# Third layer's sum in turns of two steps, with the wait for each landing taken out of GpSimd's loop

## The edit

TensorE and VectorE take the seven unrolled steps in turns of 2, 2, 1, 1 and 1: in a turn, first the gathers and scatters of its steps, then its ordered sums. GpSimd no longer waits for its own DMAs inside the loop. Before a turn it waits until the turn two back has been summed, then issues the DMAs of the turn's steps as their indices are staged. The ordered sum has two places of 128 columns in its PSUM bank, by even and odd step. VectorE adds the sums of the turn before, then selects for the steps of its own turn. ScalarE's code stays as it is.

```diff
+
+
             forward_setup()
             sums = psum[:, 0:3, :].rearrange("p b c -> p (b c)")
             rowsP = [psum[:, 3 + r, 0:FH * P] for r in range(4)]
+            TURNS = ((0, 1), (2, 3), (4,), (5,), (6,))
+            assert FU == 7
+
             def nat_bank(u):
-                return psum[:, 7, 0:WIN]
+                return psum[:, 7, u % FU % 2 * WIN:(u % FU % 2 + 1) * WIN]
             def nat_slot(u):
                 return nat_sel[2 if u == FU - 1 else u % 2]
@@ -1331,15 +1336,18 @@
                 def _(pool):
                     with pool.Fori(0, FG) as q:
                         with pool.Fori(0, AW // FU) as it:
-                            for u in range(FU):
-                                pool.wait_ge(sem("staged"), q * AW + it * FU + (u + 1))
+                            for i, turn in enumerate(TURNS):
+                                pool.wait_ge(sem("natsum"), q * AW + it * FU + (turn[0] + 7 - len(TURNS[i - 1])))
                                 pool.sem_inc(sem("issued"), 1)
-                                for k in range(FK):
-                                    pool.indirect_dma_start(
-                                        out=nat_rows[u][:, k, :], out_offset=None, in_=table,
-                                        in_offset=bass.IndirectOffsetOnAxis(ap=nat_idx[u][:, k:k + 1], axis=0)
-                                    ).then_inc(sem(f"g{u}"), 16)
-                                pool.wait_ge(sem(f"g{u}"), q * (AW // FU * 16 * FK) + it * (16 * FK) + 16 * FK)
+                                for u in turn:
+                                    pool.wait_ge(sem("staged"), q * AW + it * FU + (u + 1))
+                                    pool.sem_inc(sem("issued"), 1)
+                                    for k in range(FK):
+                                        pool.indirect_dma_start(
+                                            out=nat_rows[u][:, k, :], out_offset=None, in_=table,
+                                            in_offset=bass.IndirectOffsetOnAxis(ap=nat_idx[u][:, k:k + 1],
+                                                                                axis=0)
+                                        ).then_inc(sem(f"g{u}"), 16)
                     for u in range(FU):
                         pool.wait_ge(sem(f"g{u}"), FN // FU * 16 * FK)
                     pool.dma_reset(range(sem("g0").num, sem("g6").num + 1))
@@ -1375,10 +1383,10 @@
                                 wT[:, bass.ds(n * FK + k, 1)], ALU.is_equal, ALU.mult)
                         ins.then_inc(sem("selected"), 1)
 
-                    def add_before(n, u):
+                    def add_before(n, u, behind=0):
 
                         b = dve.value_load(base_i[0:1, bass.ds(n, 1)], min_val=0, max_val=N)
-                        dve.wait_ge(sem("natsum"), n + 7)
+                        dve.wait_ge(sem("natsum"), n + (7 + behind))
                         dve.wait_ge(sem("added"), n + 1)
                         win = acc[:, bass.ds(b, WIN)]
                         nc.vector.tensor_tensor(win, win, nat_bank((u - 1) % FU), ALU.add
@@ -1387,20 +1395,21 @@
                     c = Chain(dve, "dve")
                     nc.vector.memset(zeros_f, 0.0).then_inc(sem("sent"), 1)
                     dve.sem_inc(sem("added"), 1)
-                    for u in range(3):
+                    for u in range(2):
                         for h in range(2):
                             to_slots(0, 0, u, h)
-                    select(0, 0)
                     with dve.Fori(0, FG) as q:
                         with dve.Fori(0, AW // FU) as it:
-                            for u in range(FU):
-                                n = q * AW + it * FU + u
-                                for h in range(2):
-                                    to_nodes(q, it, u, h)
-                                for h in range(2):
-                                    to_slots(q, it, u + 3, h)
-                                add_before(n, u)
-                                select(n + 1, (u + 1) % FU)
+                            for i, turn in enumerate(TURNS):
+                                for u in turn:
+                                    for h in range(2):
+                                        to_slots(q, it, u + 2, h)
+                                        to_nodes(q, it, u, h)
+                                behind = len(TURNS[i - 1]) - 1
+                                for u in range(turn[0] - behind, turn[0] + 1):
+                                    add_before(q * AW + it * FU + u, u, turn[0] - u)
+                                for u in turn:
+                                    select(q * AW + it * FU + u, u)
                         dve.wait_ge(sem("closed"), q + 1)
                         dve.wait_ge(sem("added"), q * AW + (AW + 1))
                         c.loop(q, FB - 1)
@@ -1470,9 +1479,10 @@
                                                     to_dst[r][:, i, :], start=False, stop=False)
                         last.then_inc(sem("scat"), 1)
 
-                    def in_order(n, u, landed):
+                    def in_order(n, u, place, landed):
+
                         pe.wait_ge(sem("selected"), n + 1)
-                        pe.wait_ge(sem("added"), n + 2)
+                        pe.wait_ge(sem("added"), n + (2 - place))
                         pe.wait_ge(sem(f"g{u}"), landed)
                         for k in range(FK):
                             last = nc.tensor.matmul(nat_bank(u), nat_rows[u][:, k, :], nat_slot(u)[:, k, :],
@@ -1498,13 +1508,14 @@
                         pe.wait_ge(sem("sent"), q + 1)
                         clear(True)
                         with pe.Fori(0, AW // FU) as it:
-                            for u in range(FU):
-                                n = q * AW + it * FU + u
-                                gather(q, it, u + 2, 0)
-                                scatter(q, it, u, 0)
-                                gather(q, it, u + 2, 1)
-                                scatter(q, it, u, 1)
-                                in_order(n, u, q * (AW // FU * 16 * FK) + it * (16 * FK) + 16 * FK)
+                            for turn in TURNS:
+                                for u in turn:
+                                    for h in range(2):
+                                        gather(q, it, u + 2, h)
+                                        scatter(q, it, u, h)
+                                for place, u in enumerate(turn):
+                                    in_order(q * AW + it * FU + u, u, place,
+                                             q * (AW // FU * 16 * FK) + it * (16 * FK) + 16 * FK)
                         clear(False)
             fence()
```

## The computation

```python
h = logmap0(x)                     # a factor for each row
h = h @ W + b                      # 128 x 128
msgs = edge_w[:, None] * h[edge_src]
h = jax.ops.segment_sum(msgs, edge_dst, num_segments=N)   # <- here
h = relu(expmap0(relu(h)))
```

## Baseline

| | |
|---|---|
| median of 3 runs | 11288.38 us (11277.62 to 11296.56) |
| profiled execution, its own time | 11311.14 us |
| span of the profile | 11309.0 us |
| mean granted TensorE clock | 0.779 |
| ordered sum's matmuls (L1478) run | from 6821.0 to 8609.2 us of the span |
| TensorE, whole span | 7751.9 us busy (69%) |
| VectorE, whole span | 6254.7 us busy (55%) |
| GpSimd, whole span | 6079.2 us busy (54%) |

### Profiler output for the unedited kernel

The page is one execution under the profiler, slowest core; times in us unless marked ns, Lnnn a source line. Parts: engine busy times, 40 slices in busy tenths (PEclk is TensorE's granted clock), DMA queues, the critical chain, the costliest instruction groups (busy, mean ns, idle before and its releaser), DMA issues. The chain is left out here.

```text
span 11309.0 us, 275511 instructions
## 1 busy us (share of the span) xinstructions
PE 7751.9 (69%) x88315; PEld 6906.9 (61%) x88351; DVE 6254.7 (55%) x21536; ACT 2649.1 (23%) x7285; POOL 6079.2 (54%) x5927
## 2 busy tenths in 40 slices
PE   5876999997999987333333437777773466666665
PEld 4875888886888873333333336666663355555554
DVE  8985666655666664111111265455456466666666
ACT  3552222222222223000000021111111233333333
POOL 1323555533555540777777605555553377777773
PEclk8988999999999998555556568888887665666665
DMA  1005555545555555222222233232232222222223
GB/s 38 0 11 139 129 132 131 133 120 121 129 130 131 131 127 208 52 52 52 52 52 52 56 92 85 79 79 77 77 81 64 61 50 50 50 50 49 50 50 68
DMA packets 826163, 930.60 MB, mean 82 GB/s; under 512 B 135365, under 2 KB 720557, under 8 KB 825709
## 3 DMA queue, kind: packets, MB, share of 16 engines
q1 hardware_dynamic: 640390, 537.10, 16.7%
q0 software_dynamic: 185216, 386.21, 16.6%
q10 hardware_dynamic: 487, 6.55, 0.2%
HBM read 801.28 MB, written 134.46 MB: 83 GB/s over the span
## 5 line engine op out<-in xcount | busy, mean ns | idle before, releaser
L475 POOL DMA_INDIRECT ring<-att_table,idx x1592 | 1742.8, 1095 | 503.3 <-issue 449.1
L475 POOL DMA_INDIRECT ring<-rel_table,idx x1568 | 1490.2, 950 | 487.1 <-issue 477.8
L542 PE MATMUL psum<-sel,ring 128*128 128x128 f32 x3136 | 726.0, 425 | 1270.8 <-DMA ring<-rel_table,idx 1270.8
L1168 PE MATMUL psum<-state,ring 128*128 128x128 bf16 x24420 | 1520.3, 221 | 50.1 <-DVE ring L1115 43.2
L1122 DVE TENSOR_SCALAR state<-iota_row,state 128x128 f32<-128x128 f32 x5684 | 1532.9, 350 | 0.0
L542 PEld LDWEIGHTS psum<-sel,ring 128*128 128x128 f32 x3136 | 678.2, 328 | 1319.1 <-issue 1319.1
L1168 PEld LDWEIGHTS psum<-state,ring 128*128 128x128 bf16 x24420 | 1383.0, 98 | 162.9 <-issue 66.6
L1338 POOL DMA_INDIRECT state<-hyp_table,state x980 | 986.2, 1006 | 831.0 <-DMA state<-hyp_table,state 487.3
L1101 POOL DMA_INDIRECT ring<-gcn_table,idx x812 | 780.5, 961 | 769.0 <-ACT idx L1146 645.3
L1101 POOL DMA_INDIRECT ring<-rows,idx x812 | 780.3, 961 | 750.2 <-ACT idx L1146 626.5
L1182 PE MATMUL psum<-state 64*128 64x128 f32 x16240 | 1125.9, 282 | 0.6 <-DVE state L1122 0.3
(11 more groups left out here) (407 smaller groups left out, 13484.4 us busy)
## 6 DMA issues: line engine op xcount, KB each, us to landing
state<-xparts SPq DMA_DIRECT2D x814, 192.0 KB
state<-drow SPq DMA_DIRECT2D x814, 160.0 KB
rel_table<-tout SPq DMA_DIRECT2D x98, 512.0 KB, 2.6
ring<-xparts SPq DMA_DIRECT2D x199, 192.0 KB, 2.5
ring<-srow SPq DMA_DIRECT2D x199, 192.0 KB, 3.2
ring<-rows SPq DMA_DIRECT2D x70, 448.0 KB
ring<-att_table,idx POOLq DMA_INDIRECT x1592
ring<-rel_table,idx POOLq DMA_INDIRECT x1568
```

The source lines that it names most:

```text
L475: pool.indirect_dma_start(out=ring[:, u, k, 0:width], out_offset=None, in_=table, in_offset=bass.IndirectOffsetOnAxis(ap=idx[:, u, k:k + 1 ...
L542: last = nc.tensor.matmul(psum[:, u % 2, 0:WIN], ring[:, u, k, 0:D], sel[:, u % 2, k, :], start=(k == 0), stop=(k == K - 1))
L1168: last = nc.tensor.matmul(rowsP[v][:, j * P:(j + 1) * P], reach[v][:, t, j * P:(j + 1) * P], xwin[v][:, t, i, :], start=(t + i == 0), stop ...
```

## Expected

GpSimd's serial issue-and-wait loop was taken to bound the third layer's sum, then its issuing alone: 7.15 us a step, saving 1.98 x 196 = 388 us, so 11288 - 388 = 10900 us, range 10835 to 11000.

## Timing with the edit

The kernel now needs 4.4% less time.

The changed kernel takes 10791.0 us, median of 8 runs (10782.59 to 10796.56), against 11286.5 us before in the same session (11277.62 to 11296.56): a ratio of 0.956, with a 95% interval of 0.955 to 0.9571. That is 495.5 us less; 388 us had been forecast.

The account below looks back on a forecast made before the run.

Parts of the forecast that it names:

- The bound before: Third layer's sum: GpSimd's serial loop, 6.2 us issuing five DMAs plus 2.96 us waiting for landing, 9.2 us a step.
- The bound after: Third layer's sum: GpSimd stays the bound, now by issuing, at 6.5 to 7.1 us a step before small additions.
- the sum two turns back: GpSimd's remaining wait: that sum lies well behind, as issuing a double turn takes some 13 us, a landing 2 to 3.
- TensorE's own step: Third layer's sum at the higher clock: two gather-scatter pairs of 2.35 us plus a 1.28 us sum, 5.98 us.
- the higher clock: TensorE's clock at which a gather takes 1.00 us, a scatter 1.35 and a sum 1.28.
- the surcharge on GpSimd's step: GpSimd's loop: 0.3 to 0.9 us for waits and loop registers atop 6.2 us of issuing, giving 6.5 to 7.1 us.
- slow stretches of TensorE: TensorE slow after gaps: with stretched DMAs, the reason for adding a little, to 7.15 us a step.
- DMAs stretched by a denser VectorE: GpSimd's DMAs lengthened by denser VectorE work: with TensorE's slow stretches, the reason for adding a little, to 7.15 us.
- The way to a slower kernel: TensorE, stopping at turn ends, stays at the lower clock: step about 11.7 us, 500 us more, 11790 us; chance 0.03.

## Review

### Why the forecast had the cause right and the size too small

The main cause of the gain: GpSimd waited after every five indirect DMAs until they had landed, about 3 us in a step of 9.1 us, before it issued the next five. Nothing needed that wait, since TensorE waits for the same rows before it reads them, and a buffer is only filled again once its old rows have been summed (ScalarE stages the indices for it only then). With that one line deleted from the kernel before, and no turns, the program took 10766 us against 11283 us. With the whole change it took 10791 us against 11287 us. With the turns kept and the wait put back, it took 11265 us.

Point by point:

- **The bound before: right.** The forecast read the stage as a serial loop, 6.2 us of issuing and 2.96 us of waiting a step. The Trainium skill's "DMA: Bandwidth & Descriptors", section "Anatomy of one DMA — SWDGE (gpsimd) path", puts the fixed cost of one DMA at about 2.0 us, mostly completion. The waits here are longer, 2.96 us on average; what they consist of no run here takes apart. The same section calls descriptor generation small; here an indirect DMA of 128 rows held GpSimd for 0.94 us (median) and a gap of 0.30 us followed, so the measurement decides: five of them make up the changed kernel's step.
- **The bound after: right.** GpSimd's issuing was to hold the stage, not TensorE and not the sum two turns back. The wait for that sum measured 8.2 us in the whole stage, in gaps no longer than those between any two DMAs. With four DMAs a step instead of five the program took 10686 us, with TensorE's work unchanged, and a step took 5.96 us; the forecast had put TensorE's own step at 5.98 us. The forecast rightly counted on the higher clock for that: at the granted clock before, 0.88, TensorE was busy 6.95 us a step, more than the 6.52 us that a step takes now.
- **The step that failed: the surcharge on GpSimd's step.** To 6.2 us of issuing the forecast added 0.3 to 0.9 us "for waits and loop registers", which gave 6.5 to 7.1 us, and then went above that to 7.15 us for slow stretches of TensorE and for DMAs stretched by a denser VectorE. Measured: 6.52 us, the low end of its own sum. The difference, 0.63 x 196 = 123 us, covers the 107 us by which the gain was undersized; it is the larger because the step times come from the two profiled executions, which differ by more than the medians.
  - The forecast names no row for the 0.9 us; the nearest that it quotes is the 0.82 us between the start of TensorE's ordered sum and GpSimd's next DMA. That was time after a landing, and it went with the wait. In the changed kernel the gap between one step's last DMA and the next step's first is the same 0.30 us as within a step, but for seven longer waits in the stage, 24.4 us or 0.12 us a step.
  - DMAs were not stretched further: their mean went from 1009 to 993 ns in the 300 us compared (1007 to 996 ns over the stage), while VectorE's busy share of the stage rose from 50% to 71%. The Trainium skill's "SBUF — State Buffer", section "Who interferes with whom", lets a VectorE instruction in a 2-port mode lock GpSimd out; no lengthening of that kind with a denser VectorE shows in these means.
  - TensorE hardly fell slow after its gaps, now 1.84 us instead of 3.37 us in the timelines: the sum and the gather after the gap took 1.35 and 1.17 us, a matmul of the sum took 281 ns on average instead of 339, and the granted clock of the stage rose from 0.88 to 0.98. Before, the sum after the 3.37 us gap took 2.50 us.
- **The way to a slower kernel: did not come.** TensorE at the lower clock throughout was to make the step 11.7 us. The clock went the other way.
- **The turns.** The forecast gave them no price of their own, and they have almost none: 0.15% faster with the wait in place (interval 0.05% to 0.24%). With the wait out, they cost a little: the kernel without turns took 10751 to 10771 us and the changed one 10783 to 10797 us, in two sessions whose medians of the kernel before differ by 4 us. The runs do not overlap, though the intervals of the ratios do (0.9527 to 0.9559 and 0.955 to 0.9571). The seven longer waits of GpSimd for staged indices, 24.4 us, which the kernel without turns does not have, are about as much as this difference of 25 us; why the indices are staged later there stays open.

### What to carry to other kernels

An engine that issues DMAs need not wait for them when their reader waits already and something else keeps a buffer from being filled too early: look for a wait between the last issue of one step and the first of the next, and price it as a whole, up to the next issue. When a serial wait goes, price the new step as the sum of the bare instructions and the gap shown between them, here 5 x (0.996 + 0.30) = 6.48 us against 6.52 us measured, as long as no other engine's step is longer. A surcharge needs a row that shows it without the wait, or it only makes the forecast timid. And when a bundle is to be judged, the one-line part of it is worth a run of its own.

### What the runs showed of the hardware beyond that

An indirect DMA of 128 rows costs GpSimd the same 0.944 to 0.947 us (median) in every one of these kernels, with four or five a step, with or without waits, and with the DMA engines' mean busy share at 0.28 or 0.42; 17 to 26% of them took longer than 1.0 us, in the kernel before the most. With the gap of 0.30 us this makes one every 1.25 us, and a floor of 6.2 us for five. TensorE's granted clock went with the gaps ahead of its sums: 0.88 over the stage in the two kernels with GpSimd's wait, where the sums' matmuls waited some 400 us for landings, and 0.98 or 0.99 in the four without it, where they waited 0 to 79 us. From the kernel before to the changed one this took some 190 us off TensorE's own busy time in the stage (1362 to 1174 us).
